# Fourier table: who rounds the phases of six heads, and clearing the stacks in two memsets

## What was changed

Four things change. For heads 5, 7 and 9 ScalarE makes no shifted copy: VectorE rounds straight from PSUM into SBUF (add and subtract the constant in one instruction), waits for that, and subtracts the phase, read from PSUM again. For heads 11, 13 and 15 ScalarE copies the phases unshifted, and GpSimd rounds them in SBUF into a free buffer (`turns`, the normalized tokens' place) and subtracts; the PSUM banks of these heads come free with ScalarE's copy. Counts of the semaphores `f_step` and `f_ready` follow from that (`shifted`, `reduced`). And the stacks are cleared by two memsets of all 128 rows instead of four of 32 and 64 rows.

```diff
--- before.py
+++ after.py
@@ -1681,6 +1681,7 @@
     SCALE = -0.15 / 8 ** 0.5
     H, M, R, COLS, FR, CHAIN, PAIRED, EARLY = 16, 16, 8, 4, 11, 8, 8, 4
     TILE_FROM, KERNELS_AT = 10, (10, 11, 14)
+    ALONE, BY_POOL = (5, 7, 9), (11, 13, 15)
     BH = BATCH * H
     ROUND = 1.5 * 2 ** 23
     TWO_PI = 6.283185
@@ -1715,6 +1716,7 @@
         sf = xt[:].rearrange("p g t -> p (g t)")
         table_rows = T["rows"]
         tb, te = table_rows[:, 0, :], table_rows[:, 1, :]
+        turns = [xn[:, i, :, :].rearrange("p k d -> p (k d)") for i in (0, 1)]
         pos_in = fr[0:FP_ROWS, FR - 1, :]
         fp_in = table_rows[0:FP_ROWS].rearrange("p a t -> p (a t)")[:, 0:H * P]
         pUU, pMV = pb("pUU", [P, 2 * GROUP]), pb("pMV", [P, 2 * GROUP])
@@ -1722,6 +1724,14 @@
         pTR, pQ, pK = pb("pTR", [P, 2 * GROUP]), pb("pQ", [P, GROUP]), pb("pK", [P, GROUP])
         pT, pR = pTR[:, 0:GROUP], pTR[:, GROUP:]
         pN, pG, pW = pTR, pM, pV
+
+        def shifted(n):
+
+            return sum(m // 2 not in ALONE for m in range(n + 1))
+
+        def reduced(n):
+
+            return sum(m // 2 not in BY_POOL for m in range(n + 1))
 
         def phase_bank(n):
 
@@ -1746,6 +1756,7 @@
         NW, SENDS, GATE_STEPS = 8, 2 * len(RUNS) + 2, 21
 
         tile_done, tile_low = sem("tile_done"), sem("tile_low")
+        p_step, p_ready, v_step = sem("pool_step"), sem("pool_ready"), sem("vector_step")
         WITH_PHASES = H - TILE_FROM
 
         def tile_bank(t):
@@ -1782,7 +1793,6 @@
             send(0)
             sp.wait_ge(cleared, 2)
             fill_stacks(sp, D, qs, ks, constants_in, False)
-            sp.wait_ge(cleared, 3)
             fill_stacks(sp, D, qs, ks, C["stack_ones_in"], True)
             send(1)
             sp.wait_ge(sent, 16 * SENDS * GROUPS)
@@ -1802,17 +1812,26 @@
                 powers(g)
             pool.wait_ge(ln_rough, GROUPS)
             pool.wait_ge(fp_low, 1)
-            for i, (stack, rows) in enumerate(((ks, slice(32, 64)), (qs, slice(32, 64)), (ks, slice(64, P)), (qs, slice(64, P)))):
+            for i, stack in enumerate((ks, qs)):
                 if i:
                     pool.wait_ge(cleared, i)
-                nc.gpsimd.memset(stack[rows].rearrange("p s j t -> p (s j t)").bitcast(F32), 0.0).then_inc(cleared, 1)
-            pool.wait_ge(cleared, 4)
+                nc.gpsimd.memset(stack[:].rearrange("p s j t -> p (s j t)").bitcast(F32), 0.0).then_inc(cleared, 1)
+            pool.wait_ge(cleared, 2)
             nc.gpsimd.memset(L[:], 0.0).then_inc(zero, 1)
             nc.gpsimd.memset(tb[:, SEQ:], 1e30)
             nc.gpsimd.memset(te[:, SEQ:], 0.0)
             for g in range(GROUPS):
                 pool.wait_ge(xn_ready, g + 1)
                 nc.gpsimd.tensor_copy(h0[:, g * GROUP_BLOCKS:(g + 1) * GROUP_BLOCKS, :], xn[:, g % 2, :, :]).then_inc(h0_ready, 1)
+            pool.wait_ge(h0_ready, GROUPS)
+            for i, n in enumerate(n for h in BY_POOL for n in (2 * h, 2 * h + 1)):
+                phase = fr[:, n // 2 % FR, n % 2 * GROUP:(n % 2 + 1) * GROUP]
+                pool.wait_ge(f_step, shifted(n))
+                if i >= 2:
+                    pool.wait_ge(p_ready, i - 1)
+                nc.gpsimd.tensor_scalar(turns[i % 2], phase, ROUND, ROUND, ALU.add, ALU.subtract).then_inc(p_step, 1)
+                pool.wait_ge(p_step, i + 1)
+                nc.gpsimd.tensor_tensor(phase, turns[i % 2], phase, ALU.subtract).then_inc(p_ready, 1)
 
         @block.vector
         def _(dve):
@@ -1849,8 +1868,14 @@
             def reduce_range(h):
 
                 for n in (2 * h, 2 * h + 1):
-                    dve.wait_ge(f_step, n + 1)
                     phase = fr[:, h % FR, n % 2 * GROUP:(n % 2 + 1) * GROUP]
+                    if h in ALONE:
+                        dve.wait_ge(u_done, n + 1)
+                        nc.vector.tensor_scalar(phase, phase_bank(n)[:], ROUND, ROUND, ALU.add, ALU.subtract).then_inc(v_step, 1)
+                        dve.wait_ge(v_step, 2 * ALONE.index(h) + n % 2 + 1)
+                        nc.vector.tensor_tensor(phase, phase, phase_bank(n)[:], ALU.subtract).then_inc(f_ready, 1)
+                        continue
+                    dve.wait_ge(f_step, shifted(n))
                     nc.vector.scalar_tensor_tensor(phase, phase, ROUND, phase_bank(n)[:], ALU.subtract, ALU.subtract).then_inc(f_ready, 1)
 
             steps = Steps(dve, st, GATE_STEPS, 0)
@@ -1922,7 +1947,8 @@
                     gate_weights()
                 if h == CHAIN + 2:
                     spread_weights()
-                reduce_range(h)
+                if h not in BY_POOL:
+                    reduce_range(h)
                 if h >= TILE_FROM:
                     tile_lows(h - TILE_FROM)
             for t in range(WITH_PHASES, WITH_PHASES + 2):
@@ -1947,10 +1973,13 @@
                     if h >= FR and n % 2 == 0:
                         act.wait_ge(n_done, h - FR + 1)
                     phase = fr[:, h % FR, n % 2 * GROUP:(n % 2 + 1) * GROUP]
-                    nc.scalar.activation(phase, phase_bank(n)[:], ACT.Copy, bias=ROUND).then_inc(f_step, 1)
+                    nc.scalar.activation(phase, phase_bank(n)[:], ACT.Copy, bias=0.0 if h in BY_POOL else ROUND).then_inc(f_step, 1)
 
             def sines(h):
-                act.wait_ge(f_ready, 2 * h + 2)
+                if h in BY_POOL:
+                    act.wait_ge(p_ready, 2 * BY_POOL.index(h) + 2)
+                else:
+                    act.wait_ge(f_ready, reduced(2 * h + 1))
                 nc.scalar.activation(fr[:, h % FR, :], fr[:, h % FR, :], ACT.Sin, scale=-TWO_PI).then_inc(s_ready, 1)
 
             act.wait_ge(phases_in, 32)
@@ -1990,7 +2019,7 @@
             act.dma_start(gl[:, 0:M], mods[0].rearrange("b (h m) -> (b h) m", m=M)).then_inc(g_in, 16)
             act.dma_start(gl[:, M:M + R], mods[1].rearrange("b (h r) -> (b h) r", r=R)).then_inc(g_in, 16)
             for h in range(4, H):
-                if h + 1 < H:
+                if h + 1 < H and h + 1 not in ALONE:
                     shift_phases(h + 1)
                 if h == CHAIN:
                     act.wait_ge(e_in, 1)
@@ -2017,7 +2046,10 @@
             def phases(h):
                 for n in (2 * h, 2 * h + 1):
                     if n >= PAIRED + 4:
-                        pe.wait_ge(f_ready, n - 3)
+                        if (n - 4) // 2 in BY_POOL:
+                            pe.wait_ge(f_step, shifted(n - 4))
+                        else:
+                            pe.wait_ge(f_ready, reduced(n - 4))
                     elif n >= PAIRED + 2:
                         pe.wait_ge(rest["qk"[n % 2]], GROUPS)
                     elif n >= 2:
@@ -2038,10 +2070,10 @@
                 if t == 0:
                     pe.wait_ge(constants_in, 16 * FIRST_CONSTANTS)
                     pe.wait_ge(C["stack_ones_in"], 16)
-                    pe.wait_ge(cleared, 4)
+                    pe.wait_ge(cleared, 2)
                     pe.wait_ge(stack_in[0], 16 * STACK_LOADS)
                 if t == WITH_PHASES:
-                    pe.wait_ge(f_ready, 2 * H - 2)
+                    pe.wait_ge(f_ready, reduced(2 * H - 3))
                 elif t > WITH_PHASES + 1:
                     pe.wait_ge(tile_low, t - 1)
                 elif t:
```

## The program it belongs to

```python
wts = _topk_sparse(gl.reshape(Bq * H, M), TOPK).reshape(Bq, H, M)     # from the pooled x
arg = jnp.einsum('hmwc,pc->hmwp', freqs, pos_kern) + phases[..., None]  # 128 phases a head
kern_masks = jnp.einsum('hmw,hmwp->hmp', amps, jnp.sin(arg))
kern = jnp.einsum('bhm,hmp->bhp', wts, kern_masks)
density = _step(kern)
causal_kern = ALPHA * density[:, :, Sq - 1:] * window
```

## The kernel as it stood

| what | value |
|---|---|
| time, median of 3 runs (lowest to highest) | 886.25 us (885.83 to 888.02) |
| the profiled execution: its time | 884.91 us |
| the profiled execution: span of its slowest core | 883.1 us (877.6 to 883.1 over the cores) |
| busy share of the span: TensorE, VectorE, ScalarE, GpSimd | 82%, 68%, 56%, 42% |
| granted TensorE clock, 20 to 40, 40 to 60, 60 to 80 us | 0.91, 0.50, 0.82 |
| VectorE, ScalarE, GpSimd busy in 40 to 60 us | 12.23, 16.74, 6.89 us |
| VectorE, ScalarE, GpSimd busy in 60 to 80 us | 14.61, 12.80, 0.00 us |

### Its profile

The page is one execution under the profiler, slowest core; times in us unless marked ns, Lnnn a source line. Parts: engine busy times, 40 slices in busy tenths (PEclk is TensorE's granted clock), DMA queues, the critical chain, the costliest instruction groups (busy, mean ns, idle before and its releaser), DMA issues. The chain is left out here.

```text
span 883.1 us, 11563 instructions; the slowest of 8 cores (877.6 to 883.1 us)
## 1 busy us (share of the span) xinstructions
PE 721.3 (82%) x3903; PEld 400.2 (45%) x3931; DVE 598.1 (68%) x1343; ACT 494.1 (56%) x747; POOL 367.7 (42%) x272
## 2 busy tenths in 40 slices
PE   3656689988777989988976599966988999999757
PEld 1322334432333674546643122224765566665445
DVE  5667989999656673226675399958665865664374
ACT  3775156678422734484733289945873454564446
POOL 3910479999501016201021109806006266456350
PEclk9859899999888999999988799997999999999969
DMA  5582484250002100000029775002000000000000
GB/s 137 154 126 38 98 167 133 46 115 9 1 0 71 44 1 0 1 1 1 0 72 308 124 237 97 10 2 81 1 0 1 1 1 2 1 1 2 0 1 12
DMA packets 32163, 46.34 MB, mean 52 GB/s; under 512 B 6457, under 2 KB 23483, under 8 KB 31214
## 3 DMA queue, kind: packets, MB, share of 16 engines
q1 hardware_dynamic: 31041, 44.77, 20.9%
q10 hardware_dynamic: 1064, 0.84, 0.3%
HBM read 36.81 MB, written 7.73 MB: 50 GB/s over the span
## 5 line engine op out<-in xcount | busy, mean ns | idle before, releaser
L1387 POOL TENSOR_TENSOR l0aa_e<-l0aa_e,l0aa_et 128x1024 f32<-128x1024 f32 (+1 forms) x53 | 112.5, 2153 | 18.6 <-DMA l0aa_et<-l0a_table 13.8
L2549 POOL TENSOR_TENSOR l1b_total<-l1b_total,l1b_e 128x448 f32<-128x448 f32 (+6 forms) x105 | 73.9, 737 | 55.5 <-ACT l1b_e L2695 55.0
L3236 ACT ACTIVATE l1aa_e<-l1aa_e 128x1536 f32<-128x1536 f32 x48 | 71.2, 1484 | 18.3 <-DVE l1aa_e L3266 13.6
L1207 DVE TENSOR_REDUCE l0a_low<-l0aa_pP 128x8 f32<-128x1024 f32 x62 | 73.3, 1217 | 9.8 <-PE l0aa_pP L1201 8.9
L1521 ACT ACTIVATE l0aa_e<-l0aa_pS 128x512 f32<-128x512 f32 x108 | 60.7, 593 | 23.7 <-PE l0aa_pS L1428 14.5
L128 POOL TENSOR_TENSOR ahead_ln_rstd<-ahead_ln_var_eps,minus_half 128x4 f32<-128x4 f32 x6 | 6.9, 1145 | 156.4 <-DVE ahead_ln_var_eps L77 156.4
L2695 ACT ACTIVATE l1b_e<-l1b_bank 128x512 f32<-128x512 f32 x56 | 33.1, 593 | 40.8 <-DVE l1b_bank L2607 40.6
L3268 DVE SCALAR_TENSOR_TENSOR l1aa_e<-l1aa_pS,l1a_ceiling 128x1536 f32<-128x1536 f32 x32 | 53.9, 1746 | 0.4 <-PE l1aa_pS L3198 0.4
L1428 PE MATMUL l0aa_pS<-l0a_qs,l0a_ks 128*128 128x512 bf16 (+3 forms) x186 | 45.6, 331 | 7.5 <-ACT l0aa_e L1521 3.2
L3198 PE MATMUL l1aa_pS<-l1a_qs,l1a_ks 128*128 128x512 bf16 (+3 forms) x182 | 40.2, 340 | 12.5 <-DVE l1aa_e L3266 5.5
L1194 PE MATMUL l0aa_pP<-l0a_ks,l0a_qs 128*128 128x512 bf16 (+3 forms) x156 | 38.2, 347 | 13.6 <-DVE l0a_low L1207 6.9
(11 more groups left out here) (528 smaller groups left out, 1848.9 us busy)
## 6 DMA issues: line engine op xcount, KB each, us to landing
l0aa_et<-l0a_table SPq DMA_DIRECT2D x4, 1536.0 KB, 9.4
l1b_near_q<-n_L_attn_b_near_by_query SPq DMA_DIRECT2D x1, 3072.0 KB, 14.3
l0aa_et<-l0a_table SPq DMA_DIRECT2D x4, 512.0 KB, 10.9
l_w<-in_L_ffn_w SPq DMA_DIRECT2D x2, 1024.0 KB, 8.3
l0a_qs<-l0a_qd SPq DMA_DIRECT2D x4, 384.0 KB
l0a_ks<-l0a_kd SPq DMA_DIRECT2D x4, 384.0 KB
l1a_ceiling<-in_causal_ceiling SPq DMA_DIRECT2D x1, 1536.0 KB, 13.2
l1a_qs<-l1a_qc SPq DMA_DIRECT2D x4, 384.0 KB
```

The costliest lines, as they stand in the source:

```text
L1207: return nc.vector.tensor_reduce(low, bank.rearrange("p (u t) -> p u t", t=P), AX.X, ALU.min)
L1387: nc.gpsimd.tensor_tensor(es, es, t, ALU.mult).then_inc(multiplied, heads)
L2549: nc.gpsimd.tensor_tensor(rows, rows, e[:, s - 2, at:at + LOCAL - kb * HALF], ALU.add).then_inc(added, 1)
L3236: nc.scalar.activation(es, es, ACT.Exp, scale=1 / ROOT).then_inc(e_done, 1)
```

## Timing with the edit

Change in run time: +1.4%.

The change makes the kernel slower: 901.05 us (median of 4 runs) against 887.13 us for the kernel before (4 runs). The ratio is 1.0144, with a 95% interval of 1.0110 to 1.0179; on 887 us that is 12.8 us, between 9.8 and 15.9. Executions clearly slowed by a lower granted clock on the cores of one die, here one of the four at 962.79 us, are left out of every ratio in this document.

A forecast was written before the change was run, and what follows sets the result against it. The change acts in the first 87 us, the Fourier table stage, whose end delay passes on through joined stages. 0.5 (first sums) + 2.5 (head 15) = 3.0 us, plus a little for the clock: 889.5 us, range 887.0 to 893.0.

The forecast's parts named there:

- 2.5 us more: End of the Fourier table stage: head 15's path grows from about 2.6 to about 5.1 us, delaying the last sums 2.5 us.
- the price of a head on GpSimd: Heads 11, 13, 15: two subtractions and two roundings on GpSimd take about 4 us a head, one after another.
- may lose clock: Ahead of the last sums TensorE idles longer and may run at a lower clock; only a little was added.
- the other two parts: Clearing by two memsets: at most 0.3 us, off the path; heads 5, 7, 9 on VectorE: sums about 0.5 us later.
- The 0.5 us: Heads 7 and 9, before the first kernel sums: VectorE's extra passes, partly given back by ScalarE, start them about 0.5 us later.
- the way to a faster kernel: Freed VectorE and ScalarE advance gate and tiles by more than GpSimd's tail costs: 884.5 us; chance of faster 0.10.

## Afterwards

### Why the prediction was wrong

The prediction was 889.5 us (range 887.0 to 893.0), some 3 us slower; measured were 12.8 us, between 9.8 and 15.9. The direction and the place were right: the sums over the last four heads wait for ScalarE's sines of the last head, 15, which now come later. The size was not: for head 15 alone, from ScalarE's copy of its phases to those sums, 2.5 us more were forecast and 5.04 came (8.31 us instead of 3.27).

**Main cause.** GpSimd rounds and subtracts three heads at 6.5 us a head, on the path to the last sums; with those three heads given back to ScalarE and VectorE the kernel was at 0.9993 of the time before (0.9968 to 1.0018), and with them alone on GpSimd at 1.0168 (1.0118 to 1.0218).

**The step that failed: the price of a head on GpSimd, "about 4 us" for two roundings and two subtractions.** It was 6.5 us. The step priced the rounding like a copy of as many elements, 0.58 us. The rounding, an addition and a subtraction of a constant in one instruction, takes 1.92 us for 512 elements, 3.3 times as much; the subtraction of two inputs took 1.27 us, near the 1.2 us that half of a 1024-element addition on GpSimd (2.35 us) had given. With a plain copy in the place of the rounding, and nothing else altered, the loss fell to 4.4 us (2.4 to 6.6), an interval that holds the predicted 3 us, and head 15 took 5.65 us from ScalarE's copy to the sums, 2.38 more than before, where 2.5 was forecast. So the chain of that head was seen rightly, one step after another, and its price was wrong. That 2.38 came so near to 2.5 is partly luck: the old path was put at about 2.6 us and was 3.27, the new one at about 5.1 and was 5.65 even at a copy's price. And the two rows from which "about 4 us" was taken add up to 3.5 (two copies and one addition of 1024 elements). The trace of the kernel before had a nearer row than the copy, an instruction of the same kind with one constant (groups of GpSimd by shape; count, busy us, mean ns, idle before):

```profile
L2420 POOL TENSOR_SCALAR l1b_near_q<-l1b_near_q 128x6144 f32<-128x6144 f32 x1 | 15.7, 15734 | 0.1
```

That is 15,734 / 6,144 = 2.56 ns an element, 1.31 us for 512, with one multiplication where the rounding has two operations. By that row a head is an estimated 5.0 us (2 x 1.31 and the addition's 2.35), still short of 6.5; no row before the change showed two operations in one GpSimd instruction.

The Trainium skill, GPSIMD Engine Reference, section "Engine selection", puts GpSimd at about half VectorE's speed for two inputs and near line rate for one input. The trace agrees for the subtraction, 1.27 us against VectorE's 0.69, and not for the rounding, which has one input: 1.92 us against VectorE's 0.68, 2.8 times as much. The measured time decides.

**A term that was left out: heads wait for one another.** The prediction took the start of head 15 as unchanged. In ScalarE's program the copy of head 13 stands behind the sines of head 11, and that of head 15 behind the sines of head 13. ScalarE waited 3.23 us for GpSimd ahead of the first of these sines and 4.24 us ahead of the second, and head 15's copy began 4.89 us later, counted from the first kernel sums (those of heads 0 to 3). Three heads of 6.5 us are also a queue: before, the phases of heads 11, 13 and 15 came to ScalarE at 64.29, 69.36 and 76.20 us, 5.1 us apart at first. This term hangs on the same price: with ScalarE's copy of head 15 moved ahead of head 13's sines only 1.71 us came back, since GpSimd was still at head 13; with a copy in place of the rounding on GpSimd the 4.24 us of waiting fell to 1.14, and of the 4.89 us 0.33 were left.

**The clock.** The prediction said that TensorE "may lose clock" and added only "a little" for it, some 0.25 us of the 889.5. TensorE idled 10.22 us ahead of the last sums, which then ran at a granted clock of 0.50: 3.64 us instead of 1.92, a term of 1.72 us. Before the change the granted clock was 1.00 there.

**What held.** The forecast had little from the other two parts, and little came: three heads on VectorE alone and the two memsets together, without GpSimd's heads, left the time within -2.8 and +1.6 us. The 0.5 us by which VectorE's passes were to put off the first kernel sums do not show: from the first step of the gate, which makes the weights of the sums, it is 8.97 us to the sums instead of 9.09, and over the eight cores the first sums begin at 57.7 to 61.4 us instead of 59.3 to 63.4. The memsets end at 31.6 us, far ahead of the first sums at 60.10, behind which the first score tile stands. Nothing behind the last sums hid the delay: from their end to the next stage it is 6.98 us, against 6.42. And the way to a faster kernel that the prediction named, by freeing VectorE and ScalarE, did not come: VectorE waited 13.23 us for its next tile.

### What to carry to other kernels

Price an instruction that moves to another engine from a row of the same kind on that engine, with as many operations and inputs, and not from a copy; where no such row exists, measure one. When several pieces move to a slower engine, add up their whole queue against the time that the faster engines leave between them, and look at what the giving engine does next in program order: here 6.5 us a head met phases that had come 5.1 to 6.8 us apart, and ScalarE's next copy stood behind its wait. The piece that ends a stage, here the last head, is the one to be most careful with: its way from copy to sums went from 3.27 to 8.31 us.

### What the runs showed of the hardware

A GpSimd instruction of 128 x 512 float32 took 0.61 us as a copy, 1.27 us as a subtraction of two inputs and 1.92 us as an addition and subtraction of constants: the two operations on one input were dearer than the one operation on two. A memset on GpSimd of 8,192 float32 a row took 6.93 us for 32, 64 and 128 rows alike.
